# Mamba stage: five instead of four products with C on GpSimd, longer buffer rings, softplus in place

## The edit

`BY_POOL` becomes states 1, 3, 5, 7 and 10. The ring of dBu buffers has six entries instead of four, the ring of products (`st`) five instead of four, and both are indexed by a count that runs over all steps. The tiles `ratio` and `lp` are gone: the three VectorE multiplications of `log1p` now read and write `sqr[0]`, the first included, and GpSimd writes lp over `u`. ScalarE's first square of the next softplus now waits for `lp`. On TensorE both z projections are issued ahead of `dx_mm` at state 0 rather than at states 1 and 2, and the B/C projection with the first half of dt goes from state 10 to state 9; ScalarE's copy of B and C goes from state 11 to state 10.

```diff
--- before.py
+++ after.py
@@ -57,10 +57,11 @@
 
     STEPS = LAYERS * NB
     UNIT = TOK + 1
-    RING = 4
+    RING = 6
+    ST = 5
     CHUNK = 4
     NCHUNK = NS // CHUNK
-    BY_POOL = (1, 4, 7, 10)
+    BY_POOL = (1, 3, 5, 7, 10)
 
     wi = [sb(f"wi{k}", [P, 2 * HALF * P], F32) for k in range(2)]
     cwb = sb("cwb", [P, TAPS, HALF * P], F32)
@@ -84,16 +85,14 @@
     mx = [sb(f"mx{q}", [P, HALF, TOK], F32) for q in range(2)]
     u = [sb(f"u{q}", [P, HALF, TOK], F32) for q in range(2)]
     sqr = [sb(f"sqr{i}", [P, HALF, TOK], F32) for i in range(NQ)]
-    ratio = sb("ratio", [P, HALF, TOK], F32)
     shifts = sb("shifts", [P, NQ + 1], F32)
-    lp = sb("lp", [P, HALF, TOK], F32)
     dt = [sb(f"dt{q}", [P, HALF, TOK], F32) for q in range(2)]
     dtx = [sb(f"dtx{q}", [P, HALF, TOK], F32) for q in range(2)]
     bcf = [sb(f"bcf{q}", [2 * NS, TOK], F32) for q in range(2)]
     Bb = [sb(f"Bb{g}", [P, CHUNK, TOK], F32) for g in range(NCHUNK)]
     Cb = [sb(f"Cb{g}", [P, CHUNK, TOK], F32) for g in range(NCHUNK)]
     dbu = [sb(f"dbu{i}", [P, HALF * UNIT], F32) for i in range(RING)]
-    st = [sb(f"st{i}", [P, HALF * UNIT], F32) for i in range(RING)]
+    st = [sb(f"st{i}", [P, HALF * UNIT], F32) for i in range(ST)]
     yz = sb("yz", [P, HALF, TOK], F32)
 
 
@@ -239,7 +238,7 @@
             def y_mm(n, i):
                 pe.wait_ge(s["pmul" if i in BY_POOL else "cmul"], products(n, i, i in BY_POOL))
                 for h in range(HALF):
-                    mm = pe.matmul(PY[:, h, used(n):TOK], ident[:], STH[i % RING][:, h, used(n):TOK],
+                    mm = pe.matmul(PY[:, h, used(n):TOK], ident[:], STH[(n * NS + i) % ST][:, h, used(n):TOK],
                                    start=False, stop=(i == NS - 1))
                 mm.then_inc(s["y_mm"], 1)
 
@@ -258,14 +257,12 @@
 
                 more, far = n + 1 < STEPS, n + 2 < STEPS
                 return {
-                    0: lambda: dx_mm(n),
-                    1: lambda: z_mm(n + 1, 0) if more else None,
-                    2: lambda: z_mm(n + 1, 1) if more else None,
+                    0: lambda: (z_mm(n + 1, 0) if more else None, z_mm(n + 1, 1) if more else None, dx_mm(n)),
                     3: lambda: ms(n + 2) if far else None,
                     4: lambda: out_mm(n - 1) if n else None,
                     6: lambda: xi_mm(n + 2, 0) if far else None,
                     7: lambda: xi_mm(n + 2, 1) if far else None,
-                    10: lambda: (bc_mm(n + 2), dt_mm(n + 2, 0)) if far else None,
+                    9: lambda: (bc_mm(n + 2), dt_mm(n + 2, 0)) if far else None,
                     11: lambda: dt_mm(n + 2, 1) if far else None,
                 }
 
@@ -284,11 +281,11 @@
             for n in range(STEPS):
                 todo = before(n)
                 for i in range(NS):
-                    if i in todo:
-                        todo[i]()
                     if i == 9 and new_layer(n):
                         pe.wait_ge(s["silu"], (n + 2) * 2 + 2)
                         wdt_mm(new_layer(n))
+                    if i in todo:
+                        todo[i]()
                     y_mm(n, i)
             out_mm(STEPS - 1)
 
@@ -352,7 +349,7 @@
 
             def decay_of_dt(n):
                 act.wait_ge(s["spread"], n * 4 + 4)
-                after(act, s["lp"], n - 1)
+                after(act, s["dt"], n - 1)
                 a(u[n % 2][:], ab[:], ACT.Exp, scale=-1.0).then_inc(s["u"], 1)
 
             def copy_z(n, h):
@@ -363,6 +360,7 @@
             def squares(n, which):
                 act.wait_ge(s["u"], n + 1)
                 after(act, s["ratio"], n * (NQ - 1))
+                after(act, s["lp"], n)
                 for i in which:
                     a(sqr[i][:], u[n % 2][:], ACT.Square, bias=shifts[:, i:i + 1]).then_inc(s["sqr"], 1)
 
@@ -397,7 +395,8 @@
                     6: lambda: squares(n + 1, (3,)) if more else None,
                     7: lambda: lead(n + 1) if more else None,
                     8: lambda: silus(n + 2 if far else None, n + 1) if more else None,
-                    11: lambda: (bc_ev(n + 2), spread(n + 2, 0)) if far else None,
+                    10: lambda: bc_ev(n + 2) if far else None,
+                    11: lambda: spread(n + 2, 0) if far else None,
                     12: lambda: spread(n + 2, 1) if far else None,
                     13: lambda: decay_of_dt(n + 2) if far else None,
                     14: lambda: squares(n + 2, (0,)) if far else None,
@@ -448,13 +447,11 @@
 
             def log1p(n):
                 dve.wait_ge(s["lead"], n + 1)
-                after(dve, s["lp"], n)
-                left = sqr[0]
+                ratio = sqr[0]
                 for i in range(1, NQ):
                     after(dve, s["ratio"], n * (NQ - 1) + i - 1)
-                    v.scalar_tensor_tensor(ratio[:], sqr[i][:], LOG1P[i][1], left[:], ALU.add,
+                    v.scalar_tensor_tensor(ratio[:], sqr[i][:], LOG1P[i][1], ratio[:], ALU.add,
                                            ALU.mult).then_inc(s["ratio"], 1)
-                    left = ratio
 
             def scan(n, i):
                 dve.wait_ge(s["dA"], n * NS + (i + 1))
@@ -462,17 +459,17 @@
                 x = DA[i % 2][:, :UNIT + TOK]
                 h = x
                 if i in BY_POOL:
-                    after(dve, s["y_mm"], n * NS + i - RING + 1)
-                    h = st[i % RING][:, :UNIT + TOK]
-                v.tensor_tensor_scan(h, x, dbu[i % RING][:, :UNIT + TOK], 0.0, ALU.mult, ALU.add).then_inc(s["scan"], 1)
+                    after(dve, s["y_mm"], n * NS + i - ST + 1)
+                    h = st[(n * NS + i) % ST][:, :UNIT + TOK]
+                v.tensor_tensor_scan(h, x, dbu[(n * NS + i) % RING][:, :UNIT + TOK], 0.0, ALU.mult, ALU.add).then_inc(s["scan"], 1)
 
             def cmul(n, i):
                 if all(k in BY_POOL for k in range(i - i % CHUNK, i)):
                     dve.wait_ge(cl[i // CHUNK], 16 * (n + 1))
-                after(dve, s["y_mm"], n * NS + i - RING + 1)
+                after(dve, s["y_mm"], n * NS + i - ST + 1)
                 dve.wait_ge(s["scan"], n * NS + (i + 1))
                 t = used(n)
-                v.tensor_tensor(STH[i % RING][:, :, t:TOK], DAH[i % 2][:, :, t:TOK],
+                v.tensor_tensor(STH[(n * NS + i) % ST][:, :, t:TOK], DAH[i % 2][:, :, t:TOK],
                                 bcast(Cb[i // CHUNK][:, i % CHUNK, t:], 1, HALF), ALU.mult).then_inc(s["cmul"], 1)
 
             def gate(n):
@@ -527,11 +524,11 @@
             def softplus(n, part):
                 if part == 0:
                     gp.wait_ge(s["ratio"], (n + 1) * (NQ - 1))
-                    gp.tensor_tensor(lp[:], u[n % 2][:], ratio[:], ALU.mult).then_inc(s["lp"], 1)
+                    gp.tensor_tensor(u[n % 2][:], u[n % 2][:], sqr[0][:], ALU.mult).then_inc(s["lp"], 1)
                 elif part == 1:
                     after(gp, s["dA"], (n - 1) * NS)
                     gp.wait_ge(s["lp"], n + 1)
-                    gp.tensor_tensor(dt[n % 2][:], lp[:], mx[n % 2][:], ALU.add).then_inc(s["dt"], 1)
+                    gp.tensor_tensor(dt[n % 2][:], u[n % 2][:], mx[n % 2][:], ALU.add).then_inc(s["dt"], 1)
                 else:
                     after(gp, s["dbu"], (n - 1) * NS)
                     gp.wait_ge(s["dt"], n + 1)
@@ -548,14 +545,14 @@
                 if i % CHUNK == 0:
                     gp.wait_ge(bl[i // CHUNK], 16 * (n + 1))
                 after(gp, s["scan"], n * NS + i - RING + 1)
-                gp.tensor_tensor(DBUH[i % RING][:, :, :TOK], dtx[n % 2][:], bcast(Bb[i // CHUNK][:, i % CHUNK, :], 1, HALF),
+                gp.tensor_tensor(DBUH[(n * NS + i) % RING][:, :, :TOK], dtx[n % 2][:], bcast(Bb[i // CHUNK][:, i % CHUNK, :], 1, HALF),
                                  ALU.mult).then_inc(s["dbu"], 1)
 
             def multiply(n, i):
                 gp.wait_ge(cl[i // CHUNK], 16 * (n + 1))
                 gp.wait_ge(s["scan"], n * NS + (i + 1))
                 t = used(n)
-                h = STH[i % RING][:, :, t:TOK]
+                h = STH[(n * NS + i) % ST][:, :, t:TOK]
                 gp.tensor_tensor(h, h, bcast(Cb[i // CHUNK][:, i % CHUNK, t:], 1, HALF), ALU.mult).then_inc(s["pmul"], 1)
 
             for i in range(RING):
```

## The computation

```python
def mamba_block(x, ip_w, cw, cb, xp_w, dtp_w, dtp_b, A_log, Dp, op_w):
    xz = jnp.einsum('bsd,ed->bse', x, ip_w)
    xi, z = jnp.split(xz, 2, axis=-1)
    ...
    xi = jax.nn.silu(conv.transpose(0, 2, 1))
    xdbl = jnp.einsum('bse,fe->bsf', xi, xp_w)
    dt, Bm, Cm = jnp.split(xdbl, [DR_, DR_ + DS_], axis=-1)
    dt = jax.nn.softplus(jnp.einsum('bsr,er->bse', dt, dtp_w) + dtp_b)
    A = -jnp.exp(A_log)
    dA = jnp.exp(dt[..., None] * A)
    dBu = dt[..., None] * Bm[:, :, None, :] * xi[..., None]

    def step(h, t):
        da, dbu, c = t
        h = da * h + dbu
        return (h, jnp.einsum('bes,bs->be', h, c))
    ...
    y = ys.transpose(1, 0, 2) + xi * Dp
    y = y * jax.nn.silu(z)
    return jnp.einsum('bse,de->bsd', y, op_w)
...
for l in range(L_):
    h = h + mamba_block(rmsnorm(h, norm_w[l]), ...)
```

## Where the time went without the edit

| | before |
|---|---|
| time, median of 3 runs | 4989.89 us (4987.56 to 4990.7) |
| profiled execution, its own time | 4988.88 us |
| its span in the profile | 4987.1 us |
| busy in the span: PE, DVE, ACT, POOL | 4330.3, 3601.4, 3104.4, 2957.4 us |
| mean granted TensorE clock | 0.942 |

### Profiler output for the unedited kernel

One profiled execution on the slowest core, in us unless ns is written; L12 is line 12 of the kernel. 1 busy time (PEld: TensorE's weight loads), 2 busy tenths in 40 slices (PEclk: granted clock), 3 DMA queues, 4 the chain that ended last, 5 costly groups with the idle time before them and its releaser, 6 DMA issues. The chain is left out here.

```text
span 4987.1 us, 64084 instructions
## 1 busy us (share of the span) xinstructions
PE 4330.3 (87%) x18792; PEld 2720.4 (55%) x18792; DVE 3601.4 (72%) x4593; ACT 3104.4 (62%) x7020; POOL 2957.4 (59%) x2190
## 2 busy tenths in 40 slices
PE   6888888888888888777776989999999899999998
PEld 3444444444444444555553656666666366666663
DVE  4988889898988999988885655555555355555563
ACT  5666666666666666667664546666655366666553
POOL 4888888888888888888884334344423033444330
PEclk8999999999999999999987999999999999999999
DMA  4333334333333333333331000000000000000000
GB/s 148 133 124 129 125 128 136 127 128 128 128 135 128 128 129 132 132 134 133 133 133 59 1 15 1 1 1 0 1 7 17 15 1 0 0 0 0 7 0 17
DMA packets 88465, 360.94 MB, mean 72 GB/s; under 512 B 11425, under 2 KB 18497, under 8 KB 88225
## 3 DMA queue, kind: packets, MB, share of 16 engines
q1 hardware_dynamic: 88224, 358.23, 20.2%
HBM read 353.47 MB, written 4.72 MB: 72 GB/s over the span
## 5 line engine op out<-in xcount | busy, mean ns | idle before, releaser
L242 PE MATMUL banks<-st,ident 128*128 128x320 f32 (+1 forms) x4096 | 1347.8, 462 | 476.3 <-DVE st L475 385.7
L551 POOL TENSOR_TENSOR dbu<-dtx,Bb 128x640 f32<-128x640 f32 x1024 | 1555.5, 1548 | 0.1
L242 PEld LDWEIGHTS banks<-st,ident 128*128 128x128 f32 x4096 | 800.2, 205 | 948.7 <-DVE st L475 556.8
L384 ACT ACTIVATE banks<-dt,aneg 128x320 f32<-128x320 f32 x2048 | 999.7, 521 | 461.0 <-DVE st L475 432.1
L467 DVE TENSOR_TENSOR_SCAN banks<-banks,dbu 128x641 f32<-128x641 f32 x768 | 1143.7, 1489 | 196.4 <-ACT banks L384 164.0
L1255 POOL TENSOR_TENSOR pb_s<-pb_s,rc_s 128x512 f32<-128x512 f32 x512 | 522.1, 1041 | 787.5 <-DVE rc_s L1212 787.5
L1206 DVE TENSOR_REDUCE nmx_s<-banks 128x2 f32<-128x512 f32 x512 | 329.9, 686 | 530.2 <-PE banks L1034 530.2
L475 DVE TENSOR_TENSOR st<-banks,Cb 128x640 f32<-128x640 f32 (+1 forms) x768 | 606.6, 790 | 57.9 <-DVE banks L467 0.5
L1149 ACT ACTIVATE pb_s<-banks,nmx_s 128x256 f32<-128x256 f32 x1024 | 471.7, 473 | 249.5 <-DVE nmx_s L1206 249.3
L559 POOL TENSOR_TENSOR st<-st,Cb 128x640 f32<-128x640 f32 (+1 forms) x256 | 377.1, 1473 | 266.6 <-DVE st L467 265.9
L939 POOL TENSOR_TENSOR pb_x<-pb_x,rc_x 128x1024 f32<-128x1024 f32 x96 | 182.7, 1903 | 375.2 <-DVE rc_x L886 375.2
(11 more groups left out here) (146 smaller groups left out, 6399.5 us busy)
## 6 DMA issues: line engine op xcount, KB each, us to landing
Bb<-scratch SPq DMA_DIRECT2D x256, 640.0 KB, 3.8
Cb<-scratch SPq DMA_DIRECT2D x256, 640.0 KB, 3.8
scratch<-bcf SPq DMA_DIRECT2D x64, 40.0 KB, 3.4
hT<-in_xT SPq DMA_DIRECT2D x1, 2048.0 KB, 8.9
cwb<-in_cw SPq DMA_DIRECT2D x8, 256.0 KB
out_xT<-hT SPq DMA_DIRECT2D x8, 256.0 KB, 2.1
wi<-in_wi SPq DMA_DIRECT2D x4, 256.0 KB
weights<-in_L_qT SPq DMA_DIRECT2D x1, 512.0 KB, 3.9
```

Source lines behind the costliest of these rows:

```text
L242: mm = pe.matmul(PY[:, h, used(n):TOK], ident[:], STH[i % RING][:, h, used(n):TOK], start=False, stop=(i == NS - 1))
L384: e = a(DAH[i % 2][:, h, :TOK], dt[n % 2][:, h, :], ACT.Exp, scale=aneg[layer(n) % 2][:, h, i:i + 1])
L551: gp.tensor_tensor(DBUH[i % RING][:, :, :TOK], dtx[n % 2][:], bcast(Bb[i // CHUNK][:, i % CHUNK, :], 1, HALF), ALU.mult).then_inc(s["dbu"], 1)
```

## On the chip

The kernel now needs 0.56% less time.

The changed kernel takes 4963.47 us (median of four runs, 4953.35 to 4967.23) against 4990.3 us before (median of four as well): a ratio of 0.9944, 95% interval 0.993 to 0.9959, 27 us less. Forecast were 4895 us, 4845 to 4960. The profiled execution took 4967.23 us, with a span of 4965.4 us and a mean granted TensorE clock of 0.957 (0.942 before).

A forecast was written before the change was run, and what follows sets the result against it. VectorE was taken as nearest to full, GpSimd behind it. Summed along both, a step falls 1.75 us to 39.0 us, 112 us in all, taken as 95 us for handshakes: 4895 us, range 4845 to 4960.

The forecast's parts named there:

- the softplus multiplications: VectorE's first softplus multiplication, 1680 ns, joins those in place, which take half; another 0.84 us goes.
- The moved product: One product with C per step leaves VectorE, some 0.75 us where it overlaps neighbours; on GpSimd it takes 1541 ns.
- GpSimd's room: GpSimd waited 1.92 us for a scan and 2.48 us for the softplus ratio each step, so it has room.
- The sum by stretches: One step summed along VectorE and GpSimd in turn: 39.0 us per step, 1.75 us less, 112 us in all.
- the late silu: Convolution matmuls stand behind state 5's later GpSimd product, so silu and the decay of state 10 come late; adds 0.8 us.
- The third stretch: From the end of scan 1 to the next ratio: 20 us before, GpSimd's twelve operations 18 us, VectorE some 18.5 us.
- the first two stretches: Ratio to state 14's scan, seven GpSimd operations, 10.6 us; then VectorE to the end of scan 1, 9.1 us.
- The direction: Whole kernel: faster by over 0.2%, chance 0.8; within 0.2% 0.08, slower 0.12.
- longer rings: Longer rings only keep the change from stalling; they remove no wait that shows.
- The rival: GpSimd's 4.5 us per pair of states 3 to 8 delays VectorE, scans wait 2.5 us more: 5045 us; slower 0.12.

## Afterwards

### Why the prediction was wrong

**What happened.** The kernel became 27 us faster, not the 95 us that were forecast, by the sum of two effects of which the prediction had neither with its right sign and size. The new order on TensorE and ScalarE gains: applied alone to the kernel before, it takes 4942.99 us against 4986.57 us, 44 us less, 0.9911. The fifth product with C on GpSimd loses: with everything else changed, four products take 4944.62 us (0.9911) and five take 4963.47 us (0.9944), 19 us more by the medians and 16 us by the ratios, and five products in the otherwise unchanged kernel take 4998.37 us (1.0015). With four products, the rings of six and five buffers and the softplus in place do nothing that can be measured: 0.9911 with them and 0.9911 without. With five products they were not tried apart. The granted TensorE clock does not explain the gain: it was 0.942 before, 0.957 in the changed kernel and 0.946 with the order alone, which is the faster of the two.

**The first term that failed: the softplus multiplications.** The prediction read that the first of VectorE's three softplus multiplications took 1.68 us and the others, whose output goes over one of their inputs, half of that, and took this place of the output for the reason. It counted on up to 0.84 us a step if the first became like the others. What made the long one long was a dBu running on GpSimd: it ended 0.68 us after that dBu. In the changed kernel all three are in place and take 4.07 us a step instead of 3.34 us; with four products, in place too, 3.35 us. With the second input read from PSUM instead of SBUF, and a comparison instead of the product as last operation (which leaves out the true value), they take 2.46 us, 0.82 us each, beside the same two dBu, and the changed kernel goes from 4963.47 to 4899.41 us. So these multiplications and GpSimd's operations exclude each other. The page "SBUF — State Buffer" of the Trainium skill says in its section "Who interferes with whom" that a VectorE instruction with two SBUF inputs contends with a GpSimd instruction that reads SBUF, that the ports which they share are an exclusive lock, and that the order of issue decides which of the two blocks. The traces agree on the exclusion, with 2.68 us for a multiplication that takes 0.82 us alone; on the order they agree only in part, since this one had started 0.44 us ahead of the second dBu and still ended behind it.

**The moved product.** The prediction counted 0.75 us a step for a product that leaves VectorE. It was worth nothing, with or without the blocking. From the first to the last gate VectorE is busy 2308.7 us with five products and 2306.6 us with four: the product went, and blocked multiplications took its place, since a fifth GpSimd operation of 1.5 us pushes the dBu of state 10 onto them beside that of state 11. With the second input from PSUM, so that nothing blocks, the product does leave: VectorE is busy 2218.0 us with five and 2256.2 us with four. But it then sits idle 270.2 us instead of 228.4 us, and five products (4899.41 us) are not faster than four (4886.1 us). Its scans wait 125 us for decays with five and 57 us with four. The decay of state 10 comes late for the reason that the prediction gave: TensorE issues the convolution's matmuls behind the y product of state 5, which GpSimd now makes, so that ScalarE's silu waits for them and the decay follows the silu. The wait of that silu, in the changed kernel and then in the same kernel with four products (us, times):

```profile
  PE banks L201: 123.9, 67
```

```profile
  PE banks L201: 11.9, 4
```

So the longer blocking explains only a small part of what the fifth product costs: taking all blocking away gained 64 us with five products and 58 us with four. Where the blocked time goes, a wait for the late decay takes its place.

**GpSimd's room.** The prediction took GpSimd's 2.48 us of waiting for the softplus result as room. It is about three times 0.82 us, the multiplications themselves, during which a dBu could not have run beside them. When lp, GpSimd's first softplus operation, was moved ahead of one dBu, the multiplications fell to 2.79 us a step, GpSimd waited 2.8 us, and the time stayed at 4964.8 us.

**The sum by stretches.** The prediction added up one step from three stretches: from the last softplus multiplication to the start of the scan of state 14, 10.6 us; from there to the end of the scan of state 1, 9.1 us; from there to the end of the next multiplications, 20 us before the change, put at 18.5 us and 0.8 us for the late silu after it. The kernel before, at the scans of states 14 and 1 and the last two multiplications:

```profile
1019.09 1.50 DVE L467 TENSOR_TENSOR_SCAN banks<-banks,dbu 128x641 f32<-128x641 f32 x1 [0.32 <-POOL dbu L551]
1026.76 1.48 DVE L467 TENSOR_TENSOR_SCAN st<-banks,dbu 128x641 f32<-128x641 f32 x1
1047.43 1.68 DVE L455 SCALAR_TENSOR_TENSOR ratio<-sqr,ratio 128x640 f32<-128x640 f32 x2
```

The third stretch runs from 1028.24 to 1049.11 us, 20.9 us and not 20. So the three add up to 39.7 us where the step took 40.76 us, and the forecast step of 39.0 us was compared with the latter: 1.06 of the 1.76 us a step that it was to gain came from the sum's own shortfall, and its priced terms give only 0.7 us. In the changed kernel the first two stretches held, 10.7 and 9.15 us in the step read. The third took 20.6 us: GpSimd's twelve operations took the 18 us that were forecast, and VectorE's multiplications, which started 1.06 us after the first of the last two dBu, took 4.40 instead of 2.5 us behind them. With nothing blocked this stretch took 18.9 us in the step read. The late decay of state 10 was hidden by the blocking; it showed, at 1.36 us in the step read, as soon as the blocking was gone.

**What was left out.** The new order had no term in the sum, though it carries the gain. In the kernel before, ScalarE waited 191.9 us for z at states 1 and 2, because TensorE issued these projections behind the y products of states 0 and 1, and its next decays came late; VectorE's scans waited 171 us for decays in all. With the order alone ScalarE's wait for z is 0 and the scans wait 68 us for decays. The B/C projection moved in the same edit and was not tried apart, so its share of the 44 us stays open.

**What held.** The direction, though it came from the order, which the sum did not price, and not from the terms that it did. The late silu held too, and, with four products, that longer rings bring nothing. The rival, that VectorE waits on GpSimd in states 3 to 8 and the total rises to 5045 us, did not come about in that size: scans in PSUM waited 98 us for dBu in the whole kernel, against 31 us before, and 79 us of that stand with the order alone and four products.

### What to carry to other kernels

When two equal instructions on VectorE differ in time, look at what GpSimd does under the long one before a cause is sought in its operands: blocked time counts as busy. Moving work to GpSimd also moves its other operations in time, and a wait of GpSimd for VectorE instructions that exclude it is not room. Reading one input from PSUM removed the exclusion here (64 us, 1.3%). Before a forecast step is compared with a measured one, add up the same stretches for the kernel before: if they do not give its measured step, the difference is no gain. An edit that only changes order needs a term too: find which engine waits for the moved instruction, and what that engine does next.

### What the runs showed of the hardware that was not expected

A blocked multiplication of 0.82 us took 2.68 us where it met two GpSimd operations back to back: it ended 0.68 us behind the second, although it had started 0.44 us before that one began. At other places of the same kernel it took 1.18 us and got in between them, and then the GpSimd pair took 3.65 instead of 3.06 us. Scans and products of VectorE with one input in PSUM showed none of this: in the changed kernel, beside a GpSimd that is busy 531.66 of 600 us, the product took 0.824 us in the mean and the scan 1.487 us, as before the change (0.823 and 1.489 us).
